# Dividing with one factor, the gate product on GpSimd, and x1 first in the row stage

### Which function is being tuned?

```python
def _bi_wkv(r, k, v, w, u, time_emb):
    ...
    num = nf + nb - ekv + euk * vf          # numerator and denominator of both scans
    den = df + db - ek + euk
    base = jax.nn.sigmoid(r) * (num / jnp.maximum(den, 1e-08))
    return base * (0.8 + 0.2 * tf)
...
x = x + _L0_ffn_ref(_L0_cond_ref(x, side, side, w0, u0, cond), gate_up, ..., down, ...)
x = x + _L1_ffn_ref(_L1_cond_ref(x, side, side, w1, u1, cond), gamma, beta, ...)
```

### Which lines change?

Layer 0's gate tanh is raised by 1 on ScalarE, and GpSimd multiplies it into the numerator ahead of the seed. The seed is an exponential of the denominator's bit pattern, for which a polynomial with one square and one quadratic factor is used: GpSimd multiplies the square (`factored`), and VectorE applies the quadratic in one operation (`divide`). In the row stage `factored` stands behind the root of y on GpSimd; on VectorE x1 comes ahead of weighing and dividing, the division ahead of the mix, and the beta addition behind it. ScalarE's seed and exponentials follow the tanh of x1. In the tail the ranges are turned after table look-up 4, and the range look-up comes ahead of look-ups 6 and 7.

```diff
 # GpSimd
 def seeded(k):
     g.tensor_tensor(G[:, i, 1, :], G[:, i, 1, :], F[:, i, 1, :], ALU.add)...
+    if l == 0:
+        g.wait_ge(s["numerator_summed"], k + 1)
+        g.wait_ge(s["gate_raised"], based_at[(b, m)] + 1)
+        g.tensor_tensor(G[:, i, 1, :], G[:, i, 1, :], xTb[:, m, :], ALU.mult).then_inc(s["numerator_gated"], 1)
     g.wait_ge(s["seed_ready"], k + 1)
     g.tensor_tensor(EU[:, i, :], G[:, i, 0, :], F[:, i, 0, :], ALU.mult)...
     g.tensor_tensor(G[:, i, 1, :], G[:, i, 1, :], F[:, i, 0, :], ALU.mult)...
+
+def factored(k):
+    i = k % 2
+    g.wait_ge(s["numerator_seeded"], k + 1)
+    g.wait_ge(s["factor_squared"], 2 * k + 1)
+    g.tensor_tensor(G[:, i, 1, :], G[:, i, 1, :], F[:, i, 0, :], ALU.mult).then_inc(s["numerator_factored"], 1)
...
 def rows(...):
     g.tensor_tensor(stat[:, RS, c:c + 1], stat[:, SSQEPS, c:c + 1], half[:, :], ALU.pow)...
+    if divide is not None:
+        factored(divide)
     if cap is not None:
         exponentials(shares[cap])
...
 def iteration(b, last):
+    if mixing(b, j)[2] is not None:
+        factored(mixing(b, j)[2])
     g.wait_ge(s["hidden_high"], e + 1)
     g.tensor_tensor(h_lo[:, j, :], Tg[:, j % 2, :], h_hi[:, j, :], ALU.subtract)...

 # ScalarE
 def seed(k):
-    a.activation(F[:, i, 0, :].bitcast(i32), G[:, i, 0, :].bitcast(i32), ACT.Copy, scale=-1.0, bias=SEED)...
+    a.activation(F[:, i, 0, :], G[:, i, 0, :].bitcast(i32), ACT.Exp, scale=SEED_SCALE, bias=SEED_BIAS)...
 def tanh_x(b, m):
     a.activation(xTb[:, m, :], xTb[:, m, :], ACT.Tanh, scale=0.5).then_inc(s["gate_tanh_ready"], 1)
+    a.wait_ge(s["gate_tanh_ready"], based_at[(b, m)] + 1)
+    a.activation(xTb[:, m, :], xTb[:, m, :], ACT.Identity, bias=1.0).then_inc(s["gate_raised"], 1)
 def rows(...):
+    if first and mixes[2] is not None:
+        squares(mixes[2])
     if first and c == 0:
         q1_row(t)
...
-    if first and mixes[1] is not None:
-        seed(mixes[1])
-    if first and mixes[3] is not None:
-        exponentials(shares[mixes[3]])
     if first:
         a.activation(y_bank(c), z[:, t, :], ACT.Tanh, scale=0.5).then_inc(s["x1_tanh_ready"], 1)
-        if mixes[2] is not None:
-            squares(mixes[2])
+        if mixes[1] is not None:
+            seed(mixes[1])
+        if mixes[3] is not None:
+            exponentials(shares[mixes[3]])
 def mix(b, i):
-    if weigh is not None and steps[weigh][2] == 0:
-        tanh_x(*steps[weigh][:2])
+    if scan is not None and steps[scan][2] == 0:
+        tanh_x(*steps[scan][:2])

 # TensorE, tail
-look_up(range(4, 8))
+look_up(range(4, 5))
 pe.wait_ge(s["ranges_updated"], B)
 ...
+look_up(range(5, 6))
 pe.wait_ge(s["ranges_in_parts"], 3)
 ...
 last.then_inc(s["range_looked_up"], 1)
+look_up(range(6, 8))

 # VectorE
-def first_factor(k):
-    nc.vector.scalar_tensor_tensor(work_ps, work_ps, factors[0][2], G[:, i, 1, :], ALU.add, ALU.mult)...
-def second_factor(k):
-    nc.vector.scalar_tensor_tensor(q1[:, m, :] if l else work_ps, F[:, i, 0, :], factors[1][2],
-                                   work_ps, ALU.add, ALU.mult).then_inc(s["quotient_ready"], 1)
-def gate_input(k):
-    nc.vector.scalar_tensor_tensor(xTb[:, m, :], xTb[:, m, :], 1.0, work_ps, ALU.add, ALU.mult)...
+def divide(k):
+    v.wait_ge(s["numerator_factored"], k + 1)
+    v.wait_ge(s["factor_squared"], 2 * k + 2)
+    nc.vector.scalar_tensor_tensor(q1[:, m, :] if l else xTb[:, m, :], work_ps, REST_SQ,
+                                   G[:, i, 1, :], ALU.add, ALU.mult).then_inc(s["quotient_ready"], 1)
 def rows(...):
-    (beta addition); start(); add_own(w); floor_under(w)
-    (x1); middle(); (mix); first_factor(r); second_factor(r); gate_input(r); (scans)
+    (beta addition here only in the very last row); ahead()
+    (x1); start(); add_own(w); floor_under(w); divide(r); (mix); (beta addition); (scans)
```

More of the change, by code:

```diff
@@ L21 @@
 BIG = float(2.0 ** 126)
-SEED = float(0x7EF311C3)
 E30 = float(np.exp(np.float64(30.0)))
@@ L41 @@
 ROUND = float(2 ** 23)
[L42 to L55, removed]
+SEED_SCALE = -float(np.log(2.0)) / 2.0 ** 23
+SEED_BIAS = 127.0 * float(np.log(2.0)) - float(np.log(1.0307378))
+LEAD, ROOT, NEAR, REST_SQ = 0.32685756, 2.65032281, 0.88099305, 1.10915772
+SQUARES = ((float(np.sqrt(LEAD)), float(-np.sqrt(LEAD) * ROOT)), (1.0, -NEAR))
 def build_program(nc, xT, kT, x, cond, w0, w1, u0, u1, gu_pack, gu_scale, dn_pack, dn_scale,
@@ L84, in build_program @@
     based_at = {(b, m): i for i, (b, m) in enumerate((b, m) for b, m, l in steps if l == 0)}
-    factors = reciprocal_factors()
+    quotient_at = {(b, m): k for k, (b, m, l) in enumerate(steps) if l == 0}
     ctx = ExitStack()
@@ L204, in build_program @@
                  "denominator_summed denominator_floored numerator_summed seed_ready denominator_seeded "
-                 "numerator_seeded factor_squared first_factor_applied quotient_ready gate_tanh_ready "
-                 "input_ready input_high input_low gate_ready up_ready silu_tanh_ready silu_ready hidden_ready "
+                 "numerator_seeded factor_squared quotient_ready gate_tanh_ready gate_raised numerator_gated numerator_factored "
+                 "input_high input_low gate_ready up_ready silu_tanh_ready silu_ready hidden_ready "
                  "hidden_high hidden_low quotient_turned quotient_rows y_ready y_squares_summed "
@@ L426, in seeded @@
                 g.tensor_tensor(G[:, i, 1, :], G[:, i, 1, :], F[:, i, 1, :], ALU.add).then_inc(s["numerator_summed"], 1)
+                b, m, l = steps[k]
+                if l == 0:
+                    g.wait_ge(s["numerator_summed"], k + 1)
+                    g.wait_ge(s["gate_raised"], based_at[(b, m)] + 1)
+                    g.tensor_tensor(G[:, i, 1, :], G[:, i, 1, :], xTb[:, m, :], ALU.mult).then_inc(s["numerator_gated"], 1)
                 g.wait_ge(s["seed_ready"], k + 1)
                 g.tensor_tensor(EU[:, i, :], G[:, i, 0, :], F[:, i, 0, :], ALU.mult).then_inc(s["denominator_seeded"], 1)
-                g.wait_ge(s["numerator_summed"], k + 1)
+                if l == 0:
+                    g.wait_ge(s["numerator_gated"], based_at[(b, m)] + 1)
+                else:
+                    g.wait_ge(s["numerator_summed"], k + 1)
                 g.tensor_tensor(G[:, i, 1, :], G[:, i, 1, :], F[:, i, 0, :], ALU.mult).then_inc(s["numerator_seeded"], 1)
+            def factored(k):
[3 more added lines that the diff above has]
+                g.tensor_tensor(G[:, i, 1, :], G[:, i, 1, :], F[:, i, 0, :], ALU.mult).then_inc(s["numerator_factored"], 1)
             def split_base(b, ms):
@@ L469, in _ @@
             seeded(0)
+            factored(0)
             exponentials(2)
@@ L473, in _ @@
             slope_signs()
+            factored(1)
             split_base(0, (0,))
@@ L479, in _ @@
             low_part(PAIRS + 2, 1)
+            factored(2)
             split_base(0, (1,))
@@ L482, in _ @@
             split_base(0, (2,))
+            factored(3)
             low_product(1)
@@ L488, in _, with rows @@
             low_product(4)
-            def rows(t, first=True, second=True, cap=None, weigh=None):
+            def rows(t, first=True, second=True, cap=None, weigh=None, divide=None):
                 c, c1 = t % TC, (t - 1) % TC
@@ L519, in mix, with mix_first @@
                 _, weigh, _, cap = mixing(b, i)
-                if cap is not None and i < PAIRS:
-                    exponentials(shares[cap])
                 if weigh is not None:
                     seeded(weigh)
+            def mix_first(b, i):
+                cap = mixing(b, i)[3]
+                if cap is not None:
+                    exponentials(shares[cap])
             def iteration(b, last):
+                mix_first(b, -1)
                 mix(b, -1)
@@ L534, in iteration @@
                         rows(TC * b, first=False)
+                    mix_first(b, j)
                     if b == 0:
@@ L539, in iteration @@
                 for c in range(TC):
-                    rows(TC * b + c, second=c > 0, cap=mixing(b, PAIRS + c)[3], weigh=mixing(b, PAIRS + c)[1])
+                    rows(TC * b + c, second=c > 0, cap=mixing(b, PAIRS + c)[3], weigh=mixing(b, PAIRS + c)[1],
+                         divide=mixing(b, PAIRS + c)[2])
             g.wait_ge(s["late_inputs_loaded"], 16 * 3)
@@ L601, in seed @@
                 a.wait_ge(s["denominator_floored"], k + 1)
-                a.activation(F[:, i, 0, :].bitcast(i32), G[:, i, 0, :].bitcast(i32), ACT.Copy, scale=-1.0, bias=SEED).then_inc(s["seed_ready"], 1)
+                a.activation(F[:, i, 0, :], G[:, i, 0, :].bitcast(i32), ACT.Exp, scale=SEED_SCALE, bias=SEED_BIAS).then_inc(s["seed_ready"], 1)
             def squares(k):
@@ L607, in squares @@
                 a.wait_ge(s["numerator_seeded"], k + 1)
-                if k >= 1 and steps[k - 1][2] == 0:
-                    a.wait_ge(s["input_ready"], based_at[steps[k - 1][:2]] + 1)
-                elif k >= 1:
+                if k >= 1:
```

(59 more changed lines are left out.)

### What does the profiler show before the change?

One profiled execution on the slowest core, in us unless ns is written; L12 is line 12 of the kernel. 1 busy time (PEld: TensorE's weight loads), 2 busy tenths in 40 slices (PEclk: granted clock), 3 DMA queues, 4 the chain that ended last, 5 costly groups with the idle time before them and its releaser, 6 DMA issues.

```text
span 601.3 us, 6121 instructions
## 1 busy us (share of the span) xinstructions
PE 407.9 (68%) x1866; PEld 185.2 (31%) x1878; DVE 494.4 (82%) x712; ACT 326.9 (54%) x628; POOL 359.3 (60%) x299
## 2 busy tenths in 40 slices
PE   0000156777866689869796997897879979996800
PEld 0000012233323234324352443343424424543500
DVE  3989847899998948999986789999867799486597
ACT  2643603555546877545666774465677544358405
POOL 2484674977765674765666567467474844536146
PEclk9999997898899899979887999797979989998555
DMA  7500020000024010001000210001000000220004
GB/s 253 194 18 17 1 70 17 19 17 18 19 86 159 19 70 19 27 11 35 19 35 1 70 37 17 19 17 37 18 1 11 26 0 1 101 80 0 1 1 107
DMA packets 14513, 25.06 MB, mean 42 GB/s; under 512 B 3152, under 2 KB 3344, under 8 KB 14480
## 3 DMA queue, kind: packets, MB, share of 16 engines
q1 hardware_dynamic: 13040, 24.62, 11.6%
q0 software_dynamic: 1440, 0.04, 0.7%
HBM read 20.42 MB, written 4.24 MB: 41 GB/s over the span
## 4 chain that ended last, share of the span: by engine, by line
DVE 44%; PE 19%; issue 18%; ACT 6%; POOL 5%; POOLq 0%; DVEq 0%; ACTq 0%
DVE F L1034 11%; DVE G L1041 7%; DVE F L1050 3%; PE ps L938 3%; PE ps L940 3%; PE ps L939 3%; DVE G L1066 3%; DVE ps L1058 3%; PE ps L835 2%; DVE Tg L1266 2%; DVE Tg L1270 2%; PE ps L836 2%; PE ps L837 2%; DVE xs L1215 2%; PE ps L885 2%
## 5 line engine op out<-in xcount | busy, mean ns | idle before, releaser
L835 PE MATMUL ps<-base_hi,wg_hi 128*128 128x512 f16 x352 | 140.8, 400 | 79.2 <-DVE Tg L1266 42.1
L836 PE MATMUL ps<-base_lo,wg_hi 128*128 128x512 f16 x352 | 140.1, 398 | 0.0
L837 PE MATMUL ps<-base_hi,wg_lo 128*128 128x512 f16 x352 | 139.7, 397 | 0.0
L532 POOL TENSOR_TENSOR h_lo<-Tg,h_hi 128x512 f16<-128x512 f32 x44 | 51.9, 1179 | 98.8 <-ACT h_hi L788 98.7
L938 PE MATMUL ps<-wd_hi,h_hi 128*128 128x512 f16 x176 | 70.8, 402 | 30.2 <-DVE xf L1190 17.3
L788 ACT ACTIVATE h_hi<-Tg 128x512 f16<-128x512 f32 x44 | 27.7, 629 | 108.5 <-DVE Tg L1270 108.5
L1041 DVE TENSOR_TENSOR_SCAN G<-ps,F 128x512 f32<-128x512 f32 x64 | 78.9, 1275 | 1.1
L835 PEld LDWEIGHTS ps<-base_hi,wg_hi 128*128 128x128 f16 x352 | 35.6, 101 | 134.1 <-DVE Tg L1266 53.7
L419 POOL TENSOR_TENSOR ekv<-E,vs 128x512 f32<-128x512 f32 x32 | 40.7, 1271 | 54.8 <-ACT E L582 34.3
L940 PE MATMUL ps<-wd_hi,h_lo 128*128 128x512 f16 x176 | 70.0, 398 | 0.6
L939 PE MATMUL ps<-wd_lo,h_hi 128*128 128x512 bf16 x164 | 66.0, 403 | 0.0
(11 more groups left out here) (169 smaller groups left out, 890.5 us busy)
## 6 DMA issues: line engine op xcount, KB each, us to landing
kbuf<-in_kT SPq DMA_DIRECT2D x32, 256.0 KB, 3.1
xTb<-in_xT SPq DMA_DIRECT2D x4, 1024.0 KB, 5.0
z<-in_x SPq DMA_DIRECT2D x4, 1024.0 KB, 10.7
out<-z SPq DMA_DIRECT2D x16, 256.0 KB, 2.7
h_lo<-in_gu_pack SPq DMA_DIRECT2D x1, 704.0 KB, 6.5
xf<-in_gu_scale SPq DMA_DIRECT2D x1, 704.0 KB, 7.8
z<-in_dn_pack SPq DMA_DIRECT2D x1, 640.0 KB, 11.7
h_hi<-in_dn_scale SPq DMA_DIRECT2D x1, 640.0 KB, 12.2
```

The lines of the kernel that those rows point to most:

```text
L532: g.tensor_tensor(h_lo[:, j, :], Tg[:, j % 2, :], h_hi[:, j, :], ALU.subtract).then_inc(s["hidden_low"], 1)
L835: nc.tensor.matmul(dst, wg_hi[:, m, cols], base_hi[:, m, :], start=(m == 0), stop=False)
L836: nc.tensor.matmul(dst, wg_hi[:, m, cols], base_lo[:, m, :], start=False, stop=False)
L837: return nc.tensor.matmul(dst, wg_lo[:, m, cols], base_hi[:, m, :], start=False, stop=(m == CT - 1))
```

### What were the times without the change?

| | |
|---|---|
| time, median of 3 (lowest to highest) | 602.71 us (602.38 to 603.23) |
| profiled execution | 603.06 us, span 601.3 us |
| TensorE busy | 407.9 us (68%) |
| VectorE busy | 494.4 us (82%), 712 instructions |
| ScalarE busy | 326.9 us (54%), 628 instructions |
| GpSimd busy | 359.3 us (60%), 299 instructions |
| chain that ended last | VectorE 44%, TensorE 19%, issue 18%, ScalarE 6%, GpSimd 5% |
| VectorE's longest waits in sum | L1181 (x1) for GpSimd's root 28.5 us; L1266 for ScalarE's tanh 24.5 us; L1190 for the tanh of x1 11.0 us |

### What was predicted before the run?

VectorE was taken to pace the FFN body of the first three batches (busy 60.56 of 66 us). Bodies 10.5, last batch 1 and tail 2 off, less beginning 3 and row stages 6, gave 4.5 us off: 598 us, range 586 to 609.

### Faster or slower?

Slower: a run takes 7.0% more time than it did.

The changed kernel takes 645.0 us (643.9 to 645.31, 4 runs) against 602.55 us (602.1 to 603.23, 4 runs): ratio 1.070, 95% interval 1.0682 to 1.0719, 42.45 us slower. The profiled execution took 645.31 us with a span of 643.6 us.

What follows compares the result with a forecast made beforehand.

Steps and rivals of the forecast that it cites:

- Row stages: Three row stages between batches: longer GpSimd queue and x1 ahead of the work that hid its wait, 2 us on each, 6 us.
- The way to the other side that was named: GpSimd's queue decides beginning (8 us lost) and row stages (4 us each): 20 against 13.5 gained, 609 us; slower overall 0.33.
- Bodies of batches 0 to 2: FFN bodies of the first three batches: five divisions each, 6 operations off VectorE, 3.5 us each, 10.5 us off.
- Beginning: Start of the kernel: VectorE loses 5.5 us of work, GpSimd gets about 10 us more with four first quotients; 3 us on.
- Tail: End of the kernel: the ranges are turned ahead of three table look-ups; 2 us off.
- Last batch: FFN body of the last batch: four operations leave VectorE, but TensorE paces it; 1 us off.

### Why was the prediction wrong?

The prediction was 598 us, 4.5 us faster, with a range of 586 to 609 us; measured were 645.0 us against 602.55. The main cause is that GpSimd's in-order queue sets when VectorE may go on, and the change put the queue's work late in two places. In the row stage x1 went ahead of the weighing and the floor, so that the seed, the exponential and all of GpSimd's products behind them start later, and the root that the next x1 needs stands at the end of them: x1's waits for the root grew from 28.5 to 61.3 us. With the old order of the rows put back alone, the changed kernel took 622.98 us, 22.0 us less, and these waits were 30.8 us; with the new order alone in the old kernel, 620.58 us, 17.9 us more than before. And at FFN pair 3 of three batches the new product stood behind a 3.7 us slice selection; with the product alone moved ahead of it, the changed kernel took 632.09 us, 12.9 us less. With both edits it took 607.91 us: 37.1 of the 42.45 us.

Point by point:

- Row stages, forecast as 2 us on for each of three stages, 6 us. This is the step that failed. The prediction saw that x1 waits for a root at the end of GpSimd's queue, and that the work which hid this wait went behind x1. It priced only the 1.2 us gate product and set about 2 us of VectorE time and the wait for the tanh against it. It did not follow what the moved work starts: floor, seed, exponential, GpSimd's first product. By the trace that product starts 7.0 us after x1 instead of 2.0, x1 of row 1 to x1 of row 2 takes 16.8 us instead of 10.9, and each stage costs 10.2 to 11.5 us, 32.0 in sum: 17.1 of it between x1 of rows 1 and 2, 10.4 between x1 of row 3 and the next batch's first gating product, where TensorE is late in turn. The gate product itself was sized well at 1.2 us: the queue is 0.9 us longer in the changed kernel, 1.2 us with the old order.
- The way to the other side that was named, GpSimd's queue with 4 us for each row stage and 8 us at the beginning, had the right engine in the rows. It priced a longer queue rather than a later start, and ended at 609 us.
- The selection at pair 3 was missed. The prediction counted what the new products add to GpSimd's busy time (39.50 of 66 us in the body, room enough) and not which operation each stands behind. VectorE's division waited 4.2 to 5.1 us there, and three such steps cost 13.0 us.
- Bodies of batches 0 to 2, forecast as 10.5 us off, because VectorE was 92% busy there. Beside the selections 0.5 us came in each of batches 1 and 2, and that of batch 0 lost 2.8 us from its third pair to its last. The division that was taken off stood behind the floor, in time in which VectorE would else have waited for ScalarE's seed and tanh: the wait ahead of the next gating product grew from 0.59 to 1.18 us, by the time of the operation that left. Putting the floor ahead of the division there, on top of the two edits, gave 2.7 us (607.91 to 605.22 us), of which 2.3 lie in the bodies. It stopped at ScalarE, which then runs from the high half of the hidden value to the tanh without a gap. In batch 0 the loss is VectorE's cap of the exponentials, which took 1.1 us longer at every second pair while GpSimd was at work; the prediction had no term for what GpSimd's work does to VectorE's own operations. In the old kernel with the new order alone the cap kept its length, and that body lost nothing.
- Beginning, forecast as 3 us on, because GpSimd gets more work there. It did (22.13 to 26.50 us between 60 and 90 us), VectorE waited 8.3 us for its new product, and the first gating product came 5.3 us later; but the third was already 1.1 us early, so nothing was left of it by then.
- Tail, forecast as 2 us off: 3.3 us. VectorE's wait for the turned ranges fell from 4.07 to 0.97 us.
- Last batch, forecast as 1 us off: nothing but the 4.3 us of the selection.

TensorE's part is a consequence. In the changed kernel its first transposes after the rows of batch 0 wait 5.49 us and the products follow at half rate. TensorE's timeline there, in the changed kernel (start, us, [idle before]):

```profile
228.23 0.61 PE L869 MATMUL ps<-identh,sgn 128*128 128x128 bf16 x4 [5.49 <-ACT sgn L695]
229.26 0.58 PE L855 MATMUL ps<-base_hi,wg_hi 128*128 128x512 f16 x1 [0.42 <-issue]
229.64 0.63 PE L856 MATMUL ps<-base_lo,wg_hi 128*128 128x512 f16 x1
230.06 0.63 PE L857 MATMUL ps<-base_hi,wg_lo 128*128 128x512 f16 x1
```

and windows, of the idle stretch and of the first products, then of the first products at that place of the kernel before (columns as in the other windows):

```profile
223.94:229.26 5.32, 0.61 (x5) 0.38 (x5) 3.57 (x6) 3.15 (x6) 4.53 (x3) 0.88 0.00 0
229.26:234.30 5.04, 5.04 (x12) 1.72 (x13) 2.34 (x5) 3.77 (x11) 2.48 (x4) 0.50 0.52 171
218.72:224.00 5.28, 5.28 (x25) 2.44 (x26) 2.83 (x5) 4.33 (x11) 1.86 (x4) 1.00 0.35 119
```

The granted clock is 0.50, the lower level of 1.2 GHz, for 12 products in 5.04 us, 0.42 us each. In the kernel before, TensorE had no such gap and ran 25 in 5.28 us at a clock of 1.00, 0.21 us each: the 12 took 2.5 us more. The Trainium skill, "TensorE: Matmul & The Clock Gate", section "Wait — 56ns, not 53.3ns?", gives 426.7 and 215.7 ns from start to start at the two levels for 512 columns; this trace agrees with 0.43 us here and 0.22 us in the kernel before. How long the low level lasts differs between runs: with only the product moved ahead of the selection it lasted 2.4 us at this place and not 5.5, and x1 of row 3 was followed by the first gating product after 5.74 us and not 7.32. Moving the beta addition and the signs early alone did not help (643.56 us), since the transposes also wait for the mix of row 2.

What stays open: with the old order and the product ahead of the selection together 5.4 us remain over the kernel before, 4.8 us of it in the rows of batch 0 against 0.9 in those of batches 1 and 2. The trace shows where: from x1 of row 3 to the first gating product batch 0 takes 7.45 us, at a granted clock of 0.79, the two others 4.57 and 4.58 at 1.00. In batch 0 TensorE had been idle for 4.44 us ahead of the transposes and ran the products behind them at the low level; in batch 1 it had been idle for 1.60 us and ran them at the high one. With the floor moved too, the profiled execution has 4.57 us at 1.00 in batch 0 as well, and its row stage costs 1.6 us. Why the idle time falls in one place or the other was not tried.

### What carries over to other kernels?

When work moves onto an engine with an in-order queue, its busy share says little: write down which operation the new one stands behind and what that one waits for, and put the new one ahead of any operation that waits for the engine it serves. When an operation is moved to be first because it is awaited, follow what the operations it overtakes would have started; if the awaited input comes out of the queue that they feed, the move closes a loop and lengthens every turn of it. An operation taken off a busy engine gains nothing where it stood in the shadow of another engine's answer; look for the wait that would open in its place.

### What did the runs show of the hardware?

The cap of the exponentials on VectorE, one input and a constant on 128x512 f32 in SBUF, was not touched by the change, yet its mean rose from 476 to 794 ns. The groups by line, before and after:

```profile
L1020 DVE TENSOR_SCALAR E<-kbuf 128x512 f32<-128x512 f32 x32 | 15.2, 476 | 0.0
L1043 DVE TENSOR_SCALAR E<-kbuf 128x512 f32<-128x512 f32 x32 | 25.4, 794 | 0.0
```

The median went from 418 to 612 ns, and the longest is 1557 ns in both. In the changed kernel with the old row order one cap took 1.37 us from 191.48, while a GpSimd product ran from 191.31 to 192.57; it ended 0.28 us after that product. In the changed kernel one took 1.13 us from 193.38 and ended at 194.51, also 0.28 us after a GpSimd product (192.95 to 194.23). In the body of batch 0 one of 1.55 us from 120.78 ended 0.28 us after a GpSimd operation on the weights (119.93 to 122.05); in the kernel before, that operation (118.25 to 120.37) was over when the cap began (121.56), and the cap took 0.42 us. The operation is as if held until GpSimd's ends, and is counted busy meanwhile: 10.2 us of VectorE's busy time came with the products that moved to GpSimd, for with the new order alone and no product moved the mean is 480 ns. The Trainium skill, "SBUF — State Buffer", section "SBUF: two separate sides", says that the two engines share a port pair which whichever starts first holds for its whole instruction while the other blocks, where VectorE's operation runs in a 2-port mode or has two inputs in SBUF. These rows agree with the block; no run here shows the mode of the cap or separates the port from another cause.

The seed as an exponential costs ScalarE what the copy cost: 628 ns mean for both.
